# Layer norm folded into the projections, x read turned from memory, causal masks in 64 by 64 quarters

### What is the reference?

```python
def _layernorm(x, axis=-1, eps=1e-05):
    m = jnp.mean(x, axis=axis, keepdims=True)
    v = jnp.var(x, axis=axis, keepdims=True)
    return (x - m) / jnp.sqrt(v + eps)
# x: (16, 256, 512) float32
x = x + attn(_layernorm(x))        # H=16 heads, KV=4, DH=32; q, k, v = x @ Wq, Wk, Wv; rotary on q and k;
                                   # causal mask; softmax(q1 k1) - lam * softmax(q2 k2), times v; group norm; Wo
x = x + xattn(_layernorm(x), ctx)  # cross attention to a context of (16, 256, 512)
x = x + ffn(_layernorm(x))         # 64 experts, 8 for each token, 192 hidden columns
```

### Which lines change?

- x is also given to the kernel in a second, turned order (`xturn`, 16 x 128 x 4 x 256), and a DMA loads it straight into xT for each sequence. The TensorE transposes, the two copies out of PSUM and the two normalising passes of stage 1 are gone.
- The mean is taken out of the weights once: in round -1 TensorE multiplies a matrix of 1/512 with each third of the weights, and VectorE subtracts the result from the four chunks of that third.
- The row factor 1/sqrt(v + eps) is multiplied in where the rotary products are made, and in ScalarE's copy of v. The statistics of x are still taken, one round later than before.
- The mask of a map is written by two matmuls of 64 by 64 weights (bf16): columns 0 to 127 of both diagonal blocks for output rows 0 to 63, columns 64 to 127 for rows 64 to 127. Half of the maps use the upper 64 weight rows and half the lower. The triangle's constant repeats every 64 rows. A nop now stands after the wait ahead of the masks.

```diff
-    turns = [["rT0", "rT1"] * s4, ["xnT0", "xnT1"] * s1, ["keyT"] * s4, ...
+    turns = [["rT0", "rT1"] * s4, [], ["keyT"] * s4, ...
+    if stages == (1,):
+        sums[0] = ["cm0", "cm1", "cm2"]
...
             sp.dma_start(wqkv_sb[:, :, s], wqkv[:, :, s]).then_inc(wqkv_in[n], 16)
+            if n == 0:
+                sp.dma_start(xT[:, :, :], xturn[0]).then_inc(xT_in, 16)
...
-                sp.wait_ge(normed[0], TT * (r + 3))
+                sp.wait_ge(measured[0], TT * (r + 2))
                 alone(sp)
-                sp.dma_start(xt[:, :, :], rows_of(x, r + 3)).then_inc(x_in, 16)
+                sp.dma_start(xt[:, :, :], rows_of(x, r + 2)).then_inc(x_in, 16)
+                bank, turn = sums["kv1"]
+                sp.wait_ge(full[bank], turn)
+                alone(sp)
+                sp.dma_start(xT[:, :, :], xturn[bass.ds(r + 2, 1), :, :, :].rearrange("o p c t -> (o p) c t")).then_inc(xT_in, 16)
...
-                nc.scalar.copy(v_next[:, t, :], ps[:, 256:512]).then_inc(freed, 1)
+                nc.scalar.activation(v_next[:, t, :], ps[:, 256:512], ACT.Identity, scale=rstd[:, t:t + 1]).then_inc(freed, 1)
...
-                if s1:
-                    halves(turns, "xnT0", xnT[:, 0:2, :])
...
-                vec.tensor_tensor(b[:, :, 0:h], src[:, :, h:DH], sin[:, 0:h].unsqueeze(1).broadcast_to([P, g, h]), ALU.mult)
-                vec.tensor_tensor(b[:, :, h:DH], src[:, :, 0:h], sin[:, h:DH].unsqueeze(1).broadcast_to([P, g, h]), ALU.mult)
-                ins = vec.tensor_tensor(a, src, cos.unsqueeze(1).broadcast_to([P, g, DH]), ALU.mult)
+                dve.wait_ge(rooted[0], (r + 1) * TT + (t + 1))
+                alone(dve)
+                scale = rstd[:, t:t + 1]
+                vec.scalar_tensor_tensor(out=b[:, :, 0:h], in0=src[:, :, h:DH], scalar=scale, op0=ALU.mult, op1=ALU.mult,
+                                         in1=sin[:, 0:h].unsqueeze(1).broadcast_to([P, g, h]))
+                vec.scalar_tensor_tensor(out=b[:, :, h:DH], in0=src[:, :, 0:h], scalar=scale, op0=ALU.mult, op1=ALU.mult,
+                                         in1=sin[:, h:DH].unsqueeze(1).broadcast_to([P, g, h]))
+                ins = vec.scalar_tensor_tensor(out=a, in0=src, scalar=scale, op0=ALU.mult, op1=ALU.mult,
+                                               in1=cos.unsqueeze(1).broadcast_to([P, g, DH]))
...
-            def normal_rows(b):
+            def measure_rows(b):
 
                 dve.wait_ge(x_in, b * 16 + 16)
                 for t in range(TT):
                     measure(0, t, xt[:, t, :], b)
-                for t in range(TT):
-                    normalise(0, t, xt[:, t, :], xn[:, t, :], b)
+
+            def centre_weights():
+
+                for n in range(3):
+                    ps, freed = filled(dve, sums, f"cm{n}")
+                    for c in range(KC):
+                        w = wqkv_sb[:, c, n * BANK:(n + 1) * BANK]
+                        ins = vec.tensor_tensor(w, w, ps, ALU.subtract)
+                    ins.then_inc(freed, 1)
...
                 if rd.key == -1:
-                    normal_rows(r + 1)
+                    measure_rows(r + 1)
+                    centre_weights()
...
-                if s1:
-                    halves(turns, "xnT1", xnT[:, 2:4, :])
...
-            if s1 and more:
-                normal_rows(r + 2)
+            if s1 and rd.key != -1:
+                measure_rows(r + 1)
...
-                for _, q in maps:
-                    diagonal = psum[:, q, 0:4 * P].rearrange("p (a b) -> p a b", a=2)[:, :, 0:P]
-                    nc.tensor.matmul(diagonal, ident_b[:, :], tri_b[:, :, :], start=True, stop=False, skip_group_check=True)
+                for q in (q for n in range(2) for _, q in maps[n::2]):
+                    mine = slice(q // 2 * HD, q // 2 * HD + HD)
+                    for to in range(2):
+                        above = psum[to * HD:to * HD + HD, q, 0:4 * P].rearrange("p (a b) -> p a b", a=2)[:, :, to * HD:P]
+                        nc.tensor.matmul(above, ident_b[mine, mine], tri_b[mine, :, 0:P - to * HD], start=True, stop=False,
+                                         skip_group_check=True)
...
                 if rd.first(1) and t == 0:
-                    pe.wait_ge(wqkv_in[part], 16)
+                    emptied(pe, sums, f"cm{part}")
...
                     pe.wait_ge(head_done[0], r * UNITS + (s + 1))
+                    alone(pe)
                     scores([(s, 1), (s + 1, 0)] if s + 1 < UNITS else [(s, 1)])
...
+            if rd.key == -1:
+                pe.wait_ge(averager, 1)
+                for n in range(3):
+                    pe.wait_ge(wqkv_in[n], 16)
+                    product(f"cm{n}", [[(average[:, :], wqkv_sb[:, c, n * BANK:(n + 1) * BANK]) for c in range(KC)]])
...
-            if s1:
-                pe.wait_ge(normed[0], (r + 2) * TT)
-                turn_chunks("xnT", xn)
...
             if s1:
-                emptied(pe, turns, "xnT0")
-                emptied(pe, turns, "xnT1")
+                pe.wait_ge(xT_in, (r + 2) * 16)
                 qkv(0, 0)
...
-    tri = np.where(np.arange(P)[None, :] > np.arange(P)[:, None], MASKED, 0.0)
+    tri = np.where(np.arange(P)[None, :] > np.arange(P)[:, None] % HD, MASKED, 0.0)
...
+        "xturn": np.asarray(x).reshape(B, T, KC, P).transpose(0, 3, 2, 1),
```

More of the change, by code:

```diff
@@ L48 @@
 GW, GB, QB, KB, VB, LAM, COLS = 0, 8, 16, 18, 20, 22, 150
-SLAB_PLAN = [("wqkv_sb", [P, KC, NQKV]), ("xt", [P, TT, D]), ("xn", [P, TT, D]), ("xnT", [P, KC, T]),
+SLAB_PLAN = [("wqkv_sb", [P, KC, NQKV]), ("xt", [P, TT, D]), ("room", [P, TT, D]), ("xT", [P, KC, T]),
              ("rope1", [P, 2, BANK]), ("rope2", [P, 2, BANK]), ("qk", [P, TT, NQK]),
@@ L96, in turn_names @@
     last = s3 and not s1 and not s2
-    turns = [["rT0", "rT1"] * s4, ["xnT0", "xnT1"] * s1, ["keyT"] * s4, [], [], [], [], ["pT0", "pT1"] * s3, [], ["qT3"] * s1]
+    turns = [["rT0", "rT1"] * s4, [], ["keyT"] * s4, [], [], [], [], ["pT0", "pT1"] * s3, [], ["qT3"] * s1]
     sums = [["gvar", "kx0", "kx1", "vx0"] * s3, ["route0", "route1"] * s4 + ["wo0", "wo1"] * s3, ["qa0", "qb0"] * s1,
@@ L158, in at, with build @@
         return self.nc.alloc_sbuf_tensor_at(name, shape, FP32, offset=self.base + offset)
-def build(nc, x, ctx, wqkv, wo, wx, wr, cols, tabs, wexp, out, table, toks):
+def build(nc, x, xturn, ctx, wqkv, wo, wx, wr, cols, tabs, wexp, out, table, toks):
     with ExitStack() as stack:
@@ L171, in build @@
         with ExitStack() as st:
-            attention(nc, st, psum, place, x, ctx, wqkv, wo, wx, wr, cols, tabs, wexp, out, table, found, tab, w_slot, w_in)
+            attention(nc, st, psum, place, x, xturn, ctx, wqkv, wo, wx, wr, cols, tabs, wexp, out, table, found, tab, w_slot, w_in)
         with ExitStack() as st:
@@ L188, in alone, with attention @@
     eng.nop(nofuse=True)
-def attention(nc, st, psum, place, x, ctx, wqkv, wo, wx, wr, cols, tabs, wexp, out, table, found, tab, w_slot, w_in):
+def attention(nc, st, psum, place, x, xturn, ctx, wqkv, wo, wx, wr, cols, tabs, wexp, out, table, found, tab, w_slot, w_in):
     def sb(name, shape, dt=FP32):
@@ L196, in sem @@
         return st.enter_context(nc.semaphore(name))
-    slab = {name: place.at(name, shape, AT[name]) for name, shape in SLAB_PLAN if name not in ("pad", "spare")}
+    slab = {name: place.at(name, shape, AT[name]) for name, shape in SLAB_PLAN if name not in ("pad", "spare", "room")}
     wqkv_sb, wo_sb, wx_sb = slab["wqkv_sb"], slab["wo_sb"], slab["wx_sb"]
@@ L204, in attention @@
     tri_b = sb("tri_b", [P, 2, P], BF16)
+    average = sb("average", [P, P])
     gnw, gnb = sb("gnw", [P, UNITS]), sb("gnb", [P, UNITS])
@@ L209, in attention @@
     keys = sb("keys", [EXPERTS, CAP + T])
-    xt, ct, xn, xn2, xnT = (slab[n] for n in ("xt", "ct", "xn", "xn2", "xnT"))
+    xt, ct, xn2, xT = (slab[n] for n in ("xt", "ct", "xn2", "xT"))
     rope1, rope2, qk, qT, kT = (slab[n] for n in ("rope1", "rope2", "qk", "qT", "kT"))
@@ L234, in attention @@
     lam_exp = sem("lam_exp")
-    x_in, ctx_in, x1_load = sem("x_in"), sem("ctx_in"), sem("x1_load")
+    x_in, xT_in, ctx_in, x1_load = sem("x_in"), sem("xT_in"), sem("ctx_in"), sem("x1_load")
+    averager = sem("averager")
     full = {n: sem(f"bank{n}_full") for n in range(4, 8)}
@@ L308, in _ @@
         sp.dma_start(ct[:, :, :], rows_of(ctx, 0)).then_inc(ctx_in, 16)
-        sp.wait_ge(normed[0], TT)
-        sp.dma_start(xt[:, :, :], rows_of(x, 1)).then_inc(x_in, 16)
         sp.wait_ge(zeroed, 3)
@@ L371, in _ @@
             body(r, ROUNDS[r])
-        with nc.sync.Fori(2, B - 3) as r:
+        with nc.sync.Fori(2, B - 2) as r:
             body(r, ROUNDS["loop"])
-        body(B - 3, ROUNDS["loop"], more=False)
         body(B - 2, ROUNDS["loop"], more=False)
@@ L382, in _ @@
     def _(pool):
+        nc.gpsimd.memset(average[:, :], 1.0 / D).then_inc(averager, 1)
         nc.gpsimd.memset(half[:, :], -0.5).then_inc(zeroed, 1)
@@ L436, in body @@
```

(10 more changed lines are left out.)

### What did one profiled run look like?

How to read it: one execution, slowest core, us unless ns; L and a number is a source line. 1 busy time by engine, 2 the same in 40 slices (tenths; PEclk the granted TensorE clock), 3 DMA queues, 4 the chain that set the end, 5 groups by cost and what they waited for, 6 DMA issues and landing times. The chain is left out here.

```text
span 1850.8 us, 29775 instructions
## 1 busy us (share of the span) xinstructions
PE 1712.2 (93%) x8898; PEld 906.8 (49%) x8898; DVE 1320.5 (71%) x3721; ACT 829.8 (45%) x2962; POOL 705.5 (38%) x903
## 2 busy tenths in 40 slices
PE   5799999999999999999999999999999879489996
PEld 2454645454555555555555555555555444223331
DVE  3576787878778778787878787878777764465553
ACT  0454545454545454545454545454545542122221
POOL 2344444444444444444444444434343330123332
PEclk9899999999999999999999999999999999699998
DMA  5000001000100010001000010100000416499994
GB/s 201 24 1 12 35 25 35 24 34 24 34 24 34 24 34 24 34 24 34 24 28 30 23 35 23 35 23 24 15 32 12 190 44 241 133 331 381 373 376 89
DMA packets 45219, 145.46 MB, mean 79 GB/s; under 512 B 3632, under 2 KB 3888, under 8 KB 44912
## 3 DMA queue, kind: packets, MB, share of 16 engines
q1 hardware_dynamic: 38000, 127.02, 18.0%
q0 software_dynamic: 7168, 17.83, 4.1%
HBM read 118.08 MB, written 26.76 MB: 78 GB/s over the span
## 5 line engine op out<-in xcount | busy, mean ns | idle before, releaser
L419 POOL TENSOR_SCALAR ex<-ex,rden 128x128 f32<-128x128 f32 (+1 forms) x512 | 403.7, 804 | 535.5 <-DVE cmul L694 535.5
L477 ACT ACTIVATE ex<-psum,low 128x128 f32<-128x128 f32 (+1 forms) x1024 | 417.0, 422 | 406.2 <-DVE low L685 405.9
L939 PE MATMUL psum<-wqkv_sb,xnT 128*128 128x512 f32 x768 | 357.4, 610 | 6.7 <-DVE rope L676 5.8
L685 DVE TENSOR_REDUCE low<-psum 128x2 f32<-128x256 f32 (+1 forms) x512 | 259.7, 549 | 58.9 <-PE psum L969 58.9
L939 PE MATMUL psum<-wo_sb,oT 128*128 128x512 f32 x512 | 226.7, 597 | 3.6 <-DVE oT L830 3.4
L939 PEld LDWEIGHTS psum<-wqkv_sb,xnT 128*128 128x128 f32 x768 | 140.9, 193 | 162.1 <-issue 162.1
L703 DVE SCALAR_TENSOR_TENSOR diff<-ex,cmul 128x128 f32<-128x128 f32 (+1 forms) x512 | 189.4, 432 | 42.7 <-POOL ex L419 42.6
L477 ACT ACTIVATION_READ_ACCUMULATOR ex<-psum,low 128x1 f32 x1024 | 211.5, 207 | 0.0
L398 POOL TENSOR_SCALAR ve<-mv 128x1 f32<-128x1 f32 x96 | 21.9, 229 | 377.9 <-DVE mv L650 377.8
L485 ACT COPY diffT<-psum 128x384 f32<-128x384 f32 x256 | 111.2, 494 | 91.5 <-PE psum L949 91.1
L939 PEld LDWEIGHTS psum<-wo_sb,oT 128*128 128x128 f32 x512 | 95.5, 191 | 113.2 <-issue 108.9
(11 more groups left out here) (170 smaller groups left out, 2437.8 us busy)
## 6 DMA issues: line engine op xcount, KB each, us to landing
w_slot<-wexp SPq DMA_DIRECT2D x32, 1536.0 KB, 15.2
w_slot<-wexp SPq DMA_DIRECT2D x32, 768.0 KB, 17.2
table<-row SPq DMA_DIRECT2D x16, 576.0 KB, 2.9
xt<-x SPq DMA_DIRECT2D x16, 512.0 KB, 3.3
ct<-ctx SPq DMA_DIRECT2D x16, 512.0 KB, 3.3
x<-x SPq DMA_DIRECT2D x16, 512.0 KB, 3.3
out<-x SPq DMA_DIRECT2D x16, 512.0 KB, 2.7
wqkv_sb<-wqkv SPq DMA_DIRECT2D x3, 1024.0 KB, 8.7
```

Of the source, the lines that this page charges most:

```text
L419: ins = nc.gpsimd.tensor_scalar(ex[:, j % 2, 2 * h, s], ex[:, j % 2, 2 * h, s], rden[:, j % 2, k:k + 1], None, ALU.mult)
L477: ins = nc.scalar.activation(ex[:, j % 2, q, s], psum[:, q, s], ACT.Exp, bias=low[:, j % 2, k:k + 1], scale=-1.0, accum_out=den[:, j % 2, ...
L685: ins = vec.tensor_reduce(low[:, j % 2, at:at + 2], psum[:, 2 * h:2 * h + 2, t * P:P + 2 * t * P], AX.X, ALU.min)
L939: return nc.tensor.matmul(out_, lhsT, rhs, start=start, stop=stop)
```

### What were the times without the change?

| | before |
|---|---|
| time, median of 3 runs (range) | 1851.73 us (1850.1 to 1853.26) |
| the profiled execution | 1852.62 us, span 1850.8 us |
| TensorE matmul busy | 1712.2 us, 93% of the span |
| VectorE busy | 1320.5 us, 71% |
| ScalarE busy | 829.8 us, 45% |
| GpSimd busy | 705.5 us, 38% |
| HBM | 118.08 MB read, 26.76 MB written, 78 GB/s over the span |

### What was expected?

The prediction took TensorE to bound the rounds and summed 12 (transposes) + 17 (masks) - 2 (start) - 3 (waits on VectorE), about 24 us less: 1828 us, between 1808 and 1846 us.

### What happened to the run time?

The edit saved 0.69% of the run time.

The kernel after takes 1839.45 us (median of 4 runs, 1838.67 to 1840.78) against 1851.82 us before (median of 4 runs): a ratio of 0.9931 with a 95% interval of [0.9919, 0.9944], 12.4 us less. The forecast was 1828 us, between 1808 and 1846 us.

What follows compares the result with a forecast made beforehand.

Steps and rivals of the forecast that it cites:

- the transposes: In the rounds: removing the eight transposes of normalised rows saves TensorE 0.88 us a round, 12 us over 14 rounds.
- the masks: At four-map visits: mask quarters run side by side, saving 0.12 to 0.2 us each, 13 to 22 us, summed as 17.
- the start: Before the first projections: centring adds some 10 us, a VectorE wait for x goes; 2 us lost.
- TensorE bounds the rounds: In the rounds: TensorE is busy 90.84 of 92 us, so work leaving its queue comes off the end almost whole.
- the case of no overlap: At the masks: quarters do not overlap, 27 us more against 12 gained, about 1867 us; chance of slower overall 0.09.
- A few us of the gain turn into waits on VectorE: Over the whole kernel: part of TensorE's gain becomes waiting on VectorE, counted as 3 us lost.
- The rotary products cost about the same with one scalar more: On VectorE: the rotary products take one more scalar at about the same cost.

### Why was the prediction right in direction and range, and twice too high in size?

The change made the kernel 12.4 us faster (1851.82 to 1839.45 us) because TensorE, which bounds the rounds, got less to do in them: a round (one step of the pipeline over the 16 sequences) fell from 93.55 to 92.77 us, 10.9 us over 14 rounds, and the start became 3 us shorter. The main part is the masks in quarters: put alone into the kernel before, they took 10.7 us off (1842.44 us beside 1853.11 us); the folded layer norm alone took 7.7 us off (1845.42 us). The two do not add up (18.4 us). By the traces 2.7 of the missing 6 us are one of a round's seven savings of 0.19 us, that of the masks ahead of the router's products: it is lost once the transposes are gone, because the output projection behind them then waits for its PSUM bank; 0.8 us are a wait of 0.06 us a round at the cross queries, which shows only with both. The rest, most of it in round 15 and behind, was not taken apart.

The size was missed by two terms counted too high, the transposes (12 us, 5 to 6 us came) and the masks (17 us, some 7 us came), and one counted too low, the start (2 us lost, 3 us gained). That the start's 5 us ran the other way is luck: it hid about a third of what the other two missed. Without it the time would have come out near 1845 us, just inside the range.

- *TensorE bounds the rounds, so what leaves its queue leaves the end.* Right for the bound: it was busy 90.84 of 92 us before and 90.48 after. Wrong as a rule for each piece, as the next two points show.
- *The eight transposes are worth their whole 0.88 us a round, 12 us.* This step failed. They stood between the router's products and the output projection, whose PSUM bank ScalarE frees after the router's exponential. With them gone TensorE waits there: 0.44 us a round came back, about 6 us, and the projection itself took 0.10 us longer behind the wait. With the router's products moved to another ring of banks, and nothing else, the kernel took 1831.54 us, a ratio of 0.9889 to the kernel before instead of 0.9931, some 8 us faster; 6.5 us of it stand in rounds 1 to 14. Before, the trace showed no wait at this place, and the prediction took that to mean that none was near, without following when the bank would come free: the exponential started only 1.09 us ahead of the projection, and at 0.46 us ahead the projection has to wait.
- *The quarters overlap and save 0.12 to 0.2 us a visit, 13 to 22 us.* The overlap was right: eight quarters with 1.5 times the columns take 0.34 us where the four full masks took 0.53 us, so the case of no overlap, priced at 1867 us, did not happen. Mis-sized was the term beside it: ahead of each of the nine mask groups of a round, also of the two that save nothing, TensorE loses 0.09 us. Seven times 0.19 us less nine times 0.09 us is 0.5 us a round, 7 us and not 17. It is not the new nop: the kernel before with the nops alone took 1852.77 us beside 1853.11 us without. It comes with the quarters alone too, and in the trace the first 64 by 64 weight load starts only at the end of the product ahead, where a full mask's load had run 0.43 us ahead of its matmul.
- *The start loses 2 us.* Wrong in sign: it gains 3 us. The prediction set some 10 us for the centring against about 8 us for a wait that goes. The three products and twelve subtractions cost 7 us at the front (projections from 20.90 instead of 13.65 us), but the projections then ran their 48 instructions in 20.76 us without a stop, where they had taken 31.3 us (13.65 to 44.94). Of these 10.5 us the pause itself is 5.8 us, some 1.7 us are the stretch at the lower clock behind it (3.44 us at 0.50), and 2.8 us a slow first run of eight instructions (6.2 us instead of 3.4), a slow stretch that now falls on the centring's products.
- *A few us of the gain turn into waits on VectorE.* About right in size: the rest of the round, 0.18 us, is 2.5 us in 14 rounds. In it are the 0.10 us of the output projection behind its wait, the longer wait for the group statistics at the round's end (0.62 to about 0.7 us) and the cross queries, which now start 0.06 us later behind ScalarE's copy of v; a wait for VectorE's differences became 0.08 us shorter.
- *The rotary products cost about the same with one scalar more.* Not quite: 680 became 740 ns for 512 columns and 420 became 480 ns for 256. That this is why the group statistics come later was only argued; no run took it apart.

The ledger of the profiled spans: 3.3 us by the first masks of round 1, 10.9 us in rounds 1 to 14, 1.1 us lost in round 15, 0.3 us gained behind it, together the 13.4 us between 1850.8 and 1837.4 us.

### What carries over to other kernels?

Work taken from the bottleneck engine is worth its time only up to the next thing that engine must wait for: look at who frees the buffer that the following instruction writes, and when, even where the trace shows no wait there today. A matmul cut into smaller tiles has to earn the change of shape ahead of it as well as its own columns, at every place where the shape changes. Two parts of a change on one engine are worth less together than alone when both run it into the same wait.

### What did the runs show of the hardware that was not expected?

- The nop between a wait and a matmul cost TensorE nothing that could be measured: ratio 1.0004 [0.9994, 1.0013] with some 140 more instructions (29918 against 29775).
- Changing from full to 64 by 64 matmuls cost 0.09 us, nine times a round; the next weight load then no longer ran ahead.
- In the first visits of round 15, where TensorE waits for the other engines, its granted clock fell lower in the trace of after (0.58 in 1448 to 1456 us, 0.71 in 1456 to 1462) than in that of before at the same work (0.79 in 1462 to 1470, then 1.00). In this stretch after lost 1.9 us of its lead (14.28 us at the masks of visit 3, 12.38 us at those of visit 4). The kernel before with the nops alone goes as before (1.00 in 1469.5 to 1474 us). The other three traces go as after: 0.64 in 1462 to 1468.5 us with the fold alone, 0.73 in 1461 to 1467 us with the quarters alone, 0.66 in 1449 to 1455 us with the router's products moved. From the masks of visit 3 to those of visit 4 it was 8.7 and 8.8 us in the first two kernels, and 10.4 to 11.4 us in these three and after. Each is one profiled execution; why the clock differs was not tried.
